# Context attention of the first layer: scores with context tokens on partitions, row maxima through DRAM, sums on GpSimd, division at the end

## The reference, cut to the stage that changes

The program is a Perceiver of two layers; only its first stage is touched. For each of 8 batch entries, 128 query tokens attend to 2048 context tokens of width 512, with 8 heads of 64 columns. All is float32.

## Time and profile before

| | |
|---|---|
| measured | 3909.53 us (3907.73 to 3918.95) |
| span of the profiled execution | 3921.2 us |
| TensorE busy over the span | 3746.8 us (96%) |
| VectorE, ScalarE, GpSimd busy | 2212.4 us (56%), 1525.4 us (39%), 1012.3 us (26%) |
| from 600 to 800 us: TensorE, VectorE, ScalarE, GpSimd busy | 199.83, 105.55, 56.24, 26.39 us of 200 |
| granted clock of TensorE from 600 to 800 us | 1.00 |
| all 128 steps: products, keys, transposes, scores (TensorE busy) | 905.0 us (L581), 464.2 us (L595), 161.3 us (L601), 145.5 us (L566) |
| one operation on 128x512 float32 | VectorE product L475 687 ns, ScalarE exponential L435 694 ns, ScalarE copy L1579 600 ns, GpSimd sum L1561 1275 ns |

### The profile page before, as it was taken

One profiled execution on the slowest core, in us unless ns is written; L12 is line 12 of the kernel. 1 busy time (PEld: TensorE's weight loads), 2 busy tenths in 40 slices (PEclk: granted clock), 3 DMA queues, 4 the chain that ended last, 5 costly groups with the idle time before them and its releaser, 6 DMA issues. The chain is left out here.

```text
span 3921.2 us, 73601 instructions
## 1 busy us (share of the span) xinstructions
PE 3746.8 (96%) x29918; PEld 2714.0 (69%) x29918; DVE 2212.4 (56%) x4864; ACT 1525.4 (39%) x3725; POOL 1012.3 (26%) x857
## 2 busy tenths in 40 slices
PE   8999999999999999999999999999999999999897
PEld 4777777777777777867756556666666666667785
DVE  4555555555555545535555413676676766766557
ACT  3233222232323323224433222555555555565444
POOL 2020201011010202002221021354554554553222
PEclk9999999999999999999999999999999999999999
DMA  4112222212121212120040574212212212101100
GB/s 151 61 59 65 65 65 65 65 55 72 48 65 44 80 42 85 54 71 23 24 134 28 169 263 127 63 20 66 65 24 66 63 26 64 52 20 31 37 2 23
DMA packets 159837, 254.81 MB, mean 65 GB/s; under 512 B 28112, under 2 KB 66640, under 8 KB 157712
## 3 DMA queue, kind: packets, MB, share of 16 engines
q1 hardware_dynamic: 121872, 188.15, 15.2%
q0 software_dynamic: 13104, 47.98, 3.7%
q10 hardware_dynamic: 24528, 13.96, 1.7%
HBM read 216.97 MB, written 33.10 MB: 64 GB/s over the span
## 5 line engine op out<-in xcount | busy, mean ns | idle before, releaser
L581 PE MATMUL swishmax_attended<-swishmax_weights_t,swishmax_context 128*128 128x128 f32 x4096 | 520.1, 275 | 3.4 <-DVE swishmax_values_t L505 3.4
L1561 POOL TENSOR_TENSOR context_partial<-context_partial,context_weights_t 128x512 f32<-128x512 f32 x300 | 382.4, 1275 | 466.4 <-ACT context_weights_t L1589 449.9
L435 ACT ACTIVATE swishmax_xes<-swishmax_score,swishmax_neg_max 128x512 f32<-128x512 f32 x256 | 177.1, 694 | 806.9 <-DVE swishmax_neg_max L470 806.9
L581 PEld LDWEIGHTS swishmax_attended<-swishmax_weights_t,swishmax_context 128*128 128x128 f32 x4096 | 487.9, 192 | 3.8 <-issue 3.8
L1770 PE MATMUL context_bank<-ahead_stream,ahead_staged 128*128 128x512 f32 x1024 | 485.3, 617 | 3.1 <-PEq L1138 1.7
L595 PE MATMUL swishmax_bank<-ahead_stream,ahead_w 128*128 128x512 f32 x1024 | 464.2, 596 | 7.4 <-DMA ahead_stream<-in_context_t_dram 7.4
L581 PE MATMUL swishmax_attended<-swishmax_weights_t,swishmax_sides 128*128 128x128 f32 x3072 | 384.9, 275 | 0.0
L581 PEld LDWEIGHTS swishmax_attended<-swishmax_weights_t,swishmax_sides 128*128 128x128 f32 x3072 | 363.6, 192 | 0.0
L1770 PEld LDWEIGHTS context_bank<-ahead_stream,ahead_staged 128*128 128x128 f32 x1024 | 189.0, 195 | 213.4 <-issue 199.0
L1779 PEld LDWEIGHTS context_bank<-ahead_w,ahead_stream 128*128 128x128 f32 x2304 | 276.9, 192 | 80.6 <-issue 55.3
L1670 DVE TENSOR_TENSOR context_weights_t<-context_weights_t,context_spread 128x512 f32<-128x512 f32 x512 | 314.7, 679 | 30.1 <-ACT context_spread L1585 25.9
(11 more groups left out here) (379 smaller groups left out, 5787.3 us busy)
## 6 DMA issues: line engine op xcount, KB each, us to landing
ahead_stream<-in_context_t_dram SPq DMA_DIRECT2D x78, 1024.0 KB, 6.1
swishmax_context<-in_context_dram POOLq DMA_DIRECT2D x32, 1024.0 KB, 5.7
swishmax_down<-_L_xattn_value_down_dram SPq DMA_DIRECT2D x64, 256.0 KB, 4.3
swishmax_up<-in_L_xattn_value_up_dram SPq DMA_DIRECT2D x32, 512.0 KB, 5.9
ahead_values<-ahead_staged SPq DMA_DIRECT2D x14, 1024.0 KB, 8.8
context_values<-ahead_values SPq DMA_DIRECT2D x56, 256.0 KB, 3.2
experts_w<-in_L_ffn_W_dram SPq DMA_DIRECT2D x16, 512.0 KB, 12.4
context_shift<-context_minima ACTq DMA_DIRECT2D x32, 256.0 KB, 4.8
```

Of the source, the lines that this page charges most:

```text
L435: nc.scalar.activation(xes[:, n % XES, r, :], score[r][:], ACT.Exp, bias=neg_max[:, e, r, c:c + 1]).then_inc(exped, 1)
L581: last = nc.tensor.matmul(product(i)[:, m, :], side(left, c, k, m), weights_t[:, n % 2, right, k, :], start=c == 0 and k == 0 and m == 0 a ...
L1561: link(nc.gpsimd.tensor_tensor(acc, acc, w_t[:, :, k, :], ALU.add))
```

```diff
-    KEYS, XES = 6, 5
+    KEYS, SLOTS, EXPS = 2, 6, 2
...
-        xes = s.sb("xes", [P, XES, HG, CH])
-        unused = s.sb("unused", [P, HG, CH])
-        weights_t = s.sb("weights_t", [P, 2, 7, 2, P])
+        raw = s.sb("raw", [P, SLOTS, HG, DC, P])
+        exps = s.sb("exps", [P, EXPS, HG, DC, P])
+        weights_x = s.sb("weights_x", [P, 2, 4, 2, P])
+        highest = s.sb("highest", [P, HG, CH])
+        folded_max = s.sb("folded_max", [P, HG, P])
+        row_min = s.sb("row_min", [P, HG])
+        minima_dram = nc.dram_tensor("swishmax_minima", (NU, P, HG), F32, kind="Internal").ap()
+        shift = s.sb("shift", [P, P, HG])
+        partial_sum = s.sb("partial_sum", [P, HG, 2, P])
+        folded_sum = s.sb("folded_sum", [P, HG, P])
+        inverse = s.sb("inverse", [P, HG, P])
+        ones = s.sb("ones", [P, P])
...
-        score = [s.ps(f"score{r}", [P, CH]) for r in range(HG)]
+        score = s.ps("score", [P, HG, CH])
...
+        def weight(which, n, k):
+            if which in (B11, B21, B22):
+                return raw[:, n % SLOTS, int(which == B22), 2 * int(which != B11) + k, :]
+            return weights_x[:, n % 2, (T1, T3, T2, T4).index(which), k, :]
+        def tallies(n):
+            u, c = divmod(n, NCH)
+            return u * (NCH + 1) + c + 1
...
-            out = [("key", 0, c + 1)] * (u == 0 and c + 1 < NCH) + [("score", u, c)] * (u < NU)
-            key, turned = [("key", u + 1, c)] * (u + 1 < NU), [("turned", u - 1, c, r) for r in range(HG)] * (1 <= u <= NU)
-            out += key + turned if n <= LAG else turned[:1] + key + turned[1:]
+            out = [("score", u, c)] * (u < NU) + [("key", *divmod(n + 1, NCH))] * (n + 1 < NU * NCH)
+            out += [("turned", u)] * (c == NCH - 1 and u < NU) + [("sums", u - 2)] * (c == 0 and u >= 2)
...
+            late = divmod(n - NCH, NCH)
+            out = [("copy", u, c)] * (u < NU) + [("exp", *late)] * (1 <= u <= NU)
+            out += [("key", *divmod(n + 1, NCH))] * (n + 1 < NU * NCH) + [("abs", *late)] * (1 <= u <= NU)
+            out += [(what, u) for what in ("minima_out", "minima_in")] * (c == NCH - 1 and u < NU)
...
+            late = divmod(n - NCH, NCH)
+            out = [("shift", *late)] * (1 <= u <= NU) + [("max", u, c)] * (u < NU and c > 0) + [("fold", u)] * (u < NU and c == NCH - 1)
+            out += [("weigh", *late)] * (1 <= u <= NU)
+            out += [("minima", u)] * (c == NCH - 1 and u < NU) + [("sums", u - 2)] * (c == 0 and u >= 2)
...
+        def pool_step(n):
+            u, c = divmod(n, NCH)
+            b, at = divmod(n, NG * NCH)
+            out = [("first_value", (n - LAG) // NCH - 1)] * (n - LAG >= NCH and (n - LAG) % NCH == 0)
+            out += [("fetch", b, at - 1)] * (0 < b < B and 1 <= at <= NCH)
+            out += [("combine_sides", b, at - 2)] * (b < B and 2 <= at < NCH + 2)
+            return out + [("tally", *divmod(n - NCH, NCH))] * (1 <= u <= NU)
...
+                    elif what == "tally":
+                        c = t[2]
+                        n = u * NCH + c
+                        pool.wait_ge(absed, n + 1)
+                        lower, upper = exps[:, n % EXPS, :, 0:2, :], exps[:, n % EXPS, :, 2:4, :]
+                        if c == 0:
+                            nc.gpsimd.tensor_tensor(partial_sum[:], lower, upper, ALU.add).then_inc(tallied, 1)
+                        else:
+                            link(nc.gpsimd.tensor_tensor(partial_sum[:], partial_sum[:], lower, ALU.add))
+                            nc.gpsimd.tensor_tensor(partial_sum[:], partial_sum[:], upper, ALU.add).then_inc(tallied, 1)
+                        pool.wait_ge(tallied, tallies(n))
+                        if c == NCH - 1:
+                            if u:
+                                pool.wait_ge(full_d, ring.count(("sums", u - 1)))
+                            nc.gpsimd.tensor_tensor(folded_sum[:], partial_sum[:, :, 0, :], partial_sum[:, :, 1, :], ALU.add).then_inc(tallied, 1)
+                            pool.wait_ge(tallied, tallies(n) + 1)
...
+                    if what == "copy":
+                        act.wait_ge(scored, n + 1)
+                        if n >= SLOTS:
+                            act.wait_ge(attended_chunk, n - SLOTS + 1)
+                        nc.scalar.copy(raw[:, n % SLOTS], score[:].rearrange("p r (k q) -> p r k q", q=P)).then_inc(copied, 1)
+                    elif what == "exp":
+                        act.wait_ge(shifted, n + 1)
+                        nc.scalar.activation(exps[:, n % EXPS], exps[:, n % EXPS], ACT.Exp).then_inc(exped, 1)
                     elif what == "abs":
-                        c, r = t[2], t[3]
-                        n = u * NCH + c
-                        act.wait_ge(weighted, n * HG + r + 1)
-                        if n:
-                            act.wait_ge(summed, (n - 1) * HG + r + 1)
-                        nc.scalar.activation(unused[:, r, :], xes[:, n % XES, r, :], ACT.Abs, accum_out=total[:, e, r, c:c + 1]).then_inc(summed, 1)
-                    elif what == "factor":
-                        act.wait_ge(spread_out, u + 1)
-                        nc.scalar.activation(factor[:, e], scale[:, e], ACT.Exp).then_inc(factored, 1)
+                        act.wait_ge(weighted, n + 1)
+                        nc.scalar.activation(exps[:, n % EXPS], raw[:, n % SLOTS], ACT.Abs).then_inc(absed, 1)
+                    elif what == "minima_out":
+                        act.wait_ge(out_d, ring.count(("turned", u)))
+                        act.dma_start(minima_dram[u], row_min[:]).then_inc(minima_landed, 16)
+                    elif what == "minima_in":
+                        act.wait_ge(minima_landed, 16 * (u + 1))
+                        if u:
+                            act.wait_ge(shifted, u * NCH)
+                        act.dma_start(shift[:].rearrange("p q r -> p (q r)"),
+                                      broadcast(minima_dram[u].rearrange("q r -> (q r)"))).then_inc(shift_landed, 16)
...
+                    if what == "shift":
+                        dve.wait_ge(shift_landed, 16 * (u + 1))
+                        dve.wait_ge(copied, n + 1)
+                        if n >= EXPS:
+                            dve.wait_ge(tallied, tallies(n - EXPS))
+                        nc.vector.tensor_tensor(exps[:, n % EXPS], raw[:, n % SLOTS], shift[:].rearrange("p q r -> p r q").unsqueeze(2).broadcast_to([P, HG, DC, P]),
+                                                ALU.add).then_inc(shifted, 1)
+                    elif what == "max":
+                        c = t[2]
+                        dve.wait_ge(copied, n + 1)
+                        if c == 1:
+                            if u:
+                                dve.wait_ge(folded, u)
+                            so_far = raw[:, (n - 1) % SLOTS].rearrange("p r k q -> p r (k q)")
+                        else:
+                            so_far = highest[:]
+                        link(nc.vector.tensor_tensor(highest[:], so_far, raw[:, n % SLOTS].rearrange("p r k q -> p r (k q)"), ALU.max))
+                    elif what == "fold":
+                        link(nc.vector.tensor_tensor(highest[:, :, 0:2 * P], highest[:, :, 0:2 * P], highest[:, :, 2 * P:], ALU.max))
+                        nc.vector.tensor_tensor(folded_max[:], highest[:, :, 0:P], highest[:, :, P:2 * P], ALU.max).then_inc(folded, 1)
                     elif what == "weigh":
-                        n, r = u * NCH + t[2], t[3]
-                        dve.wait_ge(exped, n * HG + r + 1)
-                        xe = xes[:, n % XES, r, :]
-                        nc.vector.tensor_tensor(xe, xe, score[r][:], ALU.mult).then_inc(weighted, 1)
-                    elif what == "combine":
-                        dve.wait_ge(maxed, (u + 1) * NCH * HG)
-                        link(nc.vector.tensor_reduce(row_min[:], neg_max[:, e], AX.X, ALU.min))
-                        nc.vector.tensor_tensor(scale[:, e], row_min[:].unsqueeze(2).broadcast_to([P, HG, NCH]), neg_max[:, e],
-                                                ALU.subtract).then_inc(spread_out, 1)
-                        dve.wait_ge(summed, (u + 1) * NCH * HG)
-                        dve.wait_ge(factored, u + 1)
-                        link(nc.vector.tensor_tensor(total[:, e], total[:, e], factor[:, e], ALU.mult))
-                        link(nc.vector.tensor_reduce(row_sum[:], total[:, e], AX.X, ALU.add))
-                        link(nc.vector.tensor_scalar(row_sum[:], row_sum[:], 1.0, None, ALU.add))
-                        link(nc.vector.reciprocal(row_sum[:], row_sum[:]))
-                        link(nc.vector.tensor_tensor(scale[:, e], factor[:, e], row_sum[:].unsqueeze(2).broadcast_to([P, HG, NCH]), ALU.mult))
-                    elif what == "scale":
-                        c = t[2]
-                        slot = (u * NCH + c) % XES
-                        for r in range(HG):
```

(123 more changed lines are left out.)

98 lines of the change are left out of this document (38 added, 60 removed).

## The result

The changed kernel took 3946.6 us (median of 4 runs, 3944.78 to 3950.32); the kernel before took 3912.91 us beside it. The ratio is 1.009, with a 95% interval of 1.0075 to 1.0105: about 34 us slower. The profiled executions span 3921.2 us before and 3943.5 us after.

A forecast was written before the change was run, and what follows sets the result against it. TensorE was taken to bound the changed stage: 119 us saved, less 18 (scores), 21 (new transposes and sum), 19 (waits) and 18 (both ends), gives 43 us less, 3867 us, range 3820 to 3930.

The forecast's parts named there:

- The removal: Changed stage, TensorE: eight transposes of a step removed, 0.93 us in each of 128 steps, about 119 us saved.
- the scores of smaller shape: Each step's scores on TensorE: two of 512 columns become eight of 128, 1.2 us instead of 1.06, 18 us added.
- each head pair's new transposes and sum: TensorE, once per head pair, 32 times: two transposes (0.25 us) and a sum over partitions (0.4 us), about 21 us added.
- a wait at them: TensorE at the transposes of the maxima: about 0.6 us lost each time behind copy, maximum and two folds, 19 us.
- The keys: Keys on TensorE in each step of the changed stage: they stay, taking 3.4 us.
- The step that failed: Changed stage: ScalarE, VectorE and GpSimd get some 4, 7 and 4 us of work per step, below 11.
- The rival named: Maxima's chain stalls TensorE 4 us per head pair, not 0.6: 109 us more, about 3976 us; chance of slower 0.16.
- The maxima's way through DRAM: Off the path in the stage's middle, since a product runs five steps after its scores; shows only at both ends.
- The 18 us for both ends of the stage: Maxima's DRAM way shows while the pipeline fills, with keys not made a unit ahead, and at its end: 18 us.

The follow-up runs named there:

- the one whose operations are shown: Changed kernel with GpSimd's sums of absolute values first and the context's block sums placed outside steps with folds: 3897.67 us, ratio 0.9919 to the kernel before.
- block sums later: Changed kernel with the four block sums of the context one step later each, order within a step unchanged: 3970.29 us, ratio 1.0118 to the kernel before.

## Why the prediction was wrong

The prediction said 43 us faster, 3867 us; the kernel became 34 us slower, 3946.6 us.

**Main cause.** GpSimd's sums of absolute values stand, in its fixed order, behind a fetch of the next context and behind the block sums of the context. The fetch may go only when TensorE has ended the products of the step. So early in 7 of the 8 batch entries, at the change from the first pair of heads to the second, the sums come late, and TensorE, which asks for them (in a matmul with ones, to add them over the partitions) before its products, stands still for 7.2 to 7.5 us. That step took 20.9 us where its like took 11.4. With GpSimd's sums moved ahead of the fetch, and nothing else changed, the wait was gone and the kernel took 0.9928 of the time of the one before (0.9909 to 0.9947) where the changed kernel takes 1.009: some 63 us, and 67.3 us by the length of the stage. With GpSimd's order left as it is and only the matmul with ones moved behind the products, the ratio was 0.9973, 46 us less (41.1 us by the length of the stage).

**The removal was sized well.** The prediction took eight transposes a step out (0.93 us), added 0.14 us for the scores of smaller shape, 0.65 us for each head pair's new transposes and sum, and 0.6 us for a wait at them: 1.9 us saved for each of 32 head pairs. A head pair (four steps) without the long waits saved 2.42 us (50.63 to 48.21), which would be 77 us for 32. The scores cost 0.03 us more per step, not 0.14: 16 recorded halves in 1.09 us are 0.068 us each, by two row groups in turn. The keys, said to stay as they were, took 3.54 us instead of 3.43 (626.10 to 629.64 us after, 618.95 to 622.38 before), which the sum did not have. The scores' 16 weight loads, recorded at some 0.19 us each, fit into the 1.09 us, so they overlap. That fits the Trainium skill, "TensorE: Matmul & The Clock Gate", Part 3, by which a weight load overlaps with running matmuls of another row group.

**The step that failed** is the sentence that ScalarE, VectorE and GpSimd get some 4, 7 and 4 us of work a step, below 11, and so stay off the path. As means they were not far off: busy times over the stage come to 3.8, 8.5 and 4.7 us a step. But they are means over 128 steps. GpSimd's work is not spread so: at a batch entry's head four fetches and four groups of block sums (5.3 us each undisturbed) fall into five steps. Before the change only one short sum of the values (0.73 us) stood among them, and TensorE had no wait at it. The change put the sums of absolute values there. The wait at the matmul with ones was not in the forecast's sum at all; only its work of 0.4 us was.

**The second missing term** is that VectorE and GpSimd slow each other. TensorE turns the folded maxima at the end of each head pair, and the last maximum and its two folds were priced at what they take alone. They take 2.35 us alone and 5.05 us beside the block sums of the context, and so TensorE waited 2.7 us for them, once in each of 7 batch entries. The step took 15.69 us in six of them and 14.05 in one where its like takes 11.4: 29 us in all. With GpSimd's sums of absolute values first and the block sums left out as well, this wait was gone, and the ratio was 0.9867 where the sums first alone gave 0.9928: 24 us, and 24.2 by the length of the stage. In three kernels that moved the block sums by a step or two, a wait of 2.4 to 3.1 us stood in the second head pair instead. In the one whose operations are shown, and in the other two alike, the folds took no longer than alone, but VectorE came to them late: its shift and its maximum took 2.28 or 2.29 us each instead of 1.22 and 1.23, and it had a normalisation to do before them. The Trainium skill, "SBUF — State Buffer", section "Who interferes with whom", says that VectorE and GpSimd share a pair of ports under an exclusive lock, and that an operation of VectorE with two inputs in SBUF contends with one of GpSimd that reads SBUF. The trace agrees: a sum of GpSimd of 1.28 us became 2.15 and VectorE's maximum of 1.23 became 2.04 where the other engine was at work, each longer by nearly what the other's operation still needed.

**The rival named** was 4 us lost per head pair through the maxima's chain (fold, transposes, VectorE held up), 3976 us. A wait of this kind exists, of 2.7 us in 7 head pairs and of 1.0 to 3.6 us in 4 more at the two ends of the stage, not in all 32, and it is the smaller of the two. The time came out nearer to this rival's than to the forecast, but mainly by the wait for GpSimd's sums, which it did not name.

**The maxima's way through DRAM** was put off the path in the middle, and that was right: with it left out the kernel took 1.0085 of the time of before (1.0062 to 1.0108), as good as the same, and the long step stayed at 20.9 us. The 18 us for both ends of the stage fit roughly, by an estimate from what is left over: the first two head pairs of the 7 batch entries took 102 us more than such pairs without waits, the savings are 77 us, and the stage grew by 43.1 us, so about 18 us are left for the ends. Without the way through DRAM the stage was 10.6 us shorter; how the rest divides is not shown.

**The clock** was not in the sum. Behind the 7.5 us wait the granted clock was 0.50 (1.2 GHz), and 16 products took 3.25 us instead of 1.95. It came behind the waits and went with them: with the matmul with ones moved, where its wait is 1.1 us, the granted clock was 1.00 from 655 to 720 us, and with the sums first and no block sums it was 1.00 from 600 to 800 us (0.97 in the changed kernel).

## What to carry to other kernels

When work is moved to an engine with spare time, read its timeline in the busiest few steps, not its mean, and ask what stands before the new work in its queue and what that waits for; here a prefetch that waits for the end of TensorE's step had been harmless until something urgent was put behind it. Put what another engine asks for soon ahead of prefetches, and ask for it as late as the order allows. Where GpSimd will work at the same time, price operations of VectorE with two SBUF inputs by rows in which it does, and the whole row of them that stands before what TensorE waits for, not only the last.

## What the runs showed of the hardware that was not expected

A small operation can be stretched most: VectorE's last fold took 0.43 us alone and 1.37 us beside a sum of GpSimd, three times as long.

The unchanged rest of the program took less time in this pair of profiles. The windows over it (columns as above), before and after:

```profile
1690.00:3921.20 2231.20, 2081.96 (x19260) 1459.97 (x19258) 1314.34 (x2894) 1044.82 (x2636) 800.59 (x661) 0.98 0.21 64
```

```profile
1733.00:3943.50 2210.50, 2072.89 (x19258) 1456.84 (x19256) 1312.87 (x2894) 1045.18 (x2636) 800.48 (x661) 0.98 0.21 65
```

It is 20.7 us less for the same instructions. By the first score matmul of the later context attention the changed kernel is 45.9 us behind (2427.4 and 2473.3 us), by the first matmul of the last stage 22.2 us (3651.1 and 3673.3 us), so it is that attention that takes less here. From the start of the next stage to the end, the kernels of the experiments have 2218.8 us (sums first), 2223.6 us (block sums later) and 2229.6 us (no way through DRAM), between the 2212.8 of the changed kernel and the 2233.6 of the kernel before. Part of this is spread between executions: the kernel before, profiled at 3921.2 us, took 3907.73 to 3918.95 us in the runs beside the changed one. By the medians the kernel is 34 us slower where its stage is 43 us longer, so some 9 us and not 20.7 are to be explained. Whether the change has a part in them is not shown; no run was made for it.
